# A silu of one column ahead of v's copy, and averages and means placed earlier in the prologue

### What is the reference?

```python
# block 1: normalized x through a shared 1x1 convolution and the two best of eight 3x3 experts
x = x + L0(_gn(x))       # L0: silu(gn(shared(x))) + sum over 2 experts of rw[k] * silu(gn(expert_k(x)))
# block 2: window attention (8x8 windows, 8 heads of 16) plus a 7x7 depthwise convolution of v
x = x + L1(_gn(x))       # L1: proj(softmax(q k^T / 4 + bias) v + dw(v)) + b
```

### What does the change do?

ScalarE gets a silu of one column into a scratch tile, directly ahead of v's copy in part 3 of each step that has silus. In the prologue GpSimd issues image 1's first expert weights ahead of y_affine(0), and x_affine(0) ahead of image 1's second expert rows; VectorE and TensorE take the second group means and average of images 0 and 1 one or a few places earlier.

```diff
+        warm = sb("warm", [C, 1])
@@ gpsimd, prologue
             form_xn(1)
             save_xn(1)
+            load_weights(1, 0)
             y_affine(0)
-            for k in range(TOP):
-                load_weights(1, k)
-                load_rows(1, k)
+            load_rows(1, 0)
+            load_weights(1, 1)
+            x_affine(0)
+            load_rows(1, 1)
             choose_affine(1)
             load_x(2)
-            x_affine(0)
             form_xn(2)
@@ scalar, step
                     if p == 3:
+                        if has2:
+                            act.activation(warm[:, :], power[:, 0:1], ACT.Silu)
                         if has1:
                             v_out(b + 1)
@@ vector, prologue
             for part in range(3):
                 residual(0, part)
+            group_means(0, 1)
             y_stats(1, 0)
-            group_means(0, 1)
             y_stats(1, 1)
@@
             for part in range(3):
                 residual(1, part)
+            group_means(1, 1)
             maxima(0, 0)
             y_stats(2, 0)
-            group_means(1, 1)
             maxima(0, 1)
@@ tensor, prologue
             average(0, 0, 3, AV16)
+            average(0, 1, 1, AV4)
             convolve(1, 1)
-            average(0, 1, 1, AV4)
             convolve(1, 2)
@@
             convolve(2, 0)
+            average(1, 1, 1, AV4)
             scores(0, 0)
-            average(1, 1, 1, AV4)
             scores(0, 1)
```

### What does the profiler show before the change?

One profiled execution on the slowest core, in us unless ns is written; L12 is line 12 of the kernel. 1 busy time (PEld: TensorE's weight loads), 2 busy tenths in 40 slices (PEclk: granted clock), 3 DMA queues, 4 the chain that ended last, 5 costly groups with the idle time before them and its releaser, 6 DMA issues.

```text
span 714.4 us, 19187 instructions
## 1 busy us (share of the span) xinstructions
PE 594.1 (83%) x6958; PEld 354.3 (50%) x6958; DVE 535.4 (75%) x967; ACT 453.3 (63%) x761; POOL 371.6 (52%) x599
## 2 busy tenths in 40 slices
PE   4417468898989898998989898998989898989891
PEld 3401133546556564655556564655656676544330
DVE  3862456698888988887988988888898878323791
ACT  2213375778677878778687877878687754446450
POOL 5145655766566766747666766756662201000282
PEclk9997575999999999999999999999999899999997
DMA  8822244647584655758484665758563344473294
GB/s 319 317 80 91 86 153 116 200 138 226 157 231 139 195 184 146 231 157 220 140 229 148 185 184 157 227 158 236 148 173 116 93 136 130 151 260 103 58 249 165
DMA packets 57603, 122.06 MB, mean 171 GB/s; under 512 B 12195, under 2 KB 29990, under 8 KB 57510
## 3 DMA queue, kind: packets, MB, share of 16 engines
q1 hardware_dynamic: 42982, 80.35, 36.7%
q0 software_dynamic: 13664, 37.35, 18.7%
q10 hardware_dynamic: 864, 3.15, 1.3%
HBM read 70.59 MB, written 41.81 MB: 157 GB/s over the span
## 4 chain that ended last, share of the span: by engine, by line
PE 48%; ACT 18%; issue 12%; DVE 9%; POOL 5%; DMA 4%; POOLq 2%; SPq 0%; DVEq 0%; ACTq 0%
PE g L1207 7%; PE g L1187 6%; ACT y L652 5%; PE pv L1272 5%; PE t L1257 5%; PE g L1391 4%; ACT vp L698 4%; DMA vt<-x 4%; PE g L1217 4%; PE s L1246 3%; PE t L1312 3%; PE g L1189 2%; PE g L1282 2%; PE s L1312 2%; PE s L1242 2%
## 5 line engine op out<-in xcount | busy, mean ns | idle before, releaser
L1000 DVE TENSOR_REDUCE mx<-s 128x8 f32<-128x512 f32 x128 | 86.9, 679 | 26.8 <-PE s L1246 26.6
L647 ACT ACTIVATE y<-g 128x512 f32<-128x512 f32 x96 | 55.7, 600 | 74.0 <-PE g L1189 62.9
L1257 PE MATMUL t<-ident,less 128*128 128x128 f32 x512 | 79.5, 279 | 15.5 <-ACT pt L719 15.5
L1004 DVE TENSOR_TENSOR less<-s,mx 128x512 f32<-128x512 f32 x128 | 88.5, 691 | 4.4
L1257 PEld LDWEIGHTS t<-ident,less 128*128 128x128 f32 x512 | 62.5, 146 | 44.2 <-issue 36.6
L1272 PE MATMUL pv<-vp,pt 128*64 128x34 f32 x2048 | 79.5, 222 | 5.2 <-DVE ot L1018 5.0
L719 ACT ACTIVATE pt<-t 128x512 f32<-128x512 f32 x128 | 74.8, 597 | 12.0 <-PE t L1257 10.8
L1187 PE MATMUL g<-xa,wsa 128*128 128x512 f16 x192 | 59.0, 420 | 27.0 <-DMA xb<-xs 14.9
L954 DVE BATCH_NORM_STATS2 st<-y 128x6 f32<-128x512 f32 x96 | 63.1, 684 | 23.6 <-ACT y L647 23.3
L1272 PEld LDWEIGHTS pv<-vp,pt 128*64 128x64 f32 x2048 | 71.4, 139 | 7.5 <-issue 3.8
L1207 PE MATMUL g<-xw,w 128*128 128x512 f32 x128 | 67.2, 649 | 2.5 <-ACT y L647 0.9
(11 more groups left out here) (179 smaller groups left out, 1302.3 us busy)
## 6 DMA issues: line engine op xcount, KB each, us to landing
xs<-xhl POOLq DMA_DIRECT2D x16, 578.0 KB, 3.5
vt<-x SPq DMA_DIRECT2D x4, 2048.0 KB, 17.5
xin<-x POOLq DMA_DIRECT2D x16, 512.0 KB, 6.8
sq_d<-qhl SPq DMA_DIRECT2D x32, 256.0 KB, 2.2
sk_d<-khl SPq DMA_DIRECT2D x32, 256.0 KB, 2.8
stack<-sk_d SPq DMA_DIRECT2D x64, 128.0 KB, 3.6
stack<-sq_d SPq DMA_DIRECT2D x64, 128.0 KB, 3.7
vt<-vst SPq DMA_DIRECT2D x128, 64.0 KB, 3.1
```

The lines of the kernel that those rows point to most:

```text
L1000: v.tensor_reduce(mx[:, p % 2, :], scored, AX.X, ALU.max).then_inc(sem["s_max"], 1)
L1004: v.tensor_tensor(less[:, p % 2, :].rearrange("p (h m) -> p h m", h=HEADS), scored, mx[:, p % 2, :].unsqueeze(2).to_broadcast([C, HEADS, T ...
L1257: last = nc.tensor.transpose(tbk[p % 2][:, C * i:C * i + C], less[:, p % 2, C * i:C * i + C], ident[:, :])
```

### What were the times without the change?

| | before |
|---|---|
| median of 3 runs | 714.65 us (714.18 to 719.37) |
| profiled execution, its own time | 716.12 us |
| its span in the profile | 714.4 us |
| TensorE busy | 594.1 us (83%) |
| VectorE busy | 535.4 us (75%) |
| ScalarE busy | 453.3 us (63%) |
| GpSimd busy | 371.6 us (52%) |
| mean granted TensorE clock | 0.951 of full speed |

### What did the forecast say?

The prediction took ScalarE to bound the kernel around the change in the steady steps. Its sum was 714.65 - 14.3 (steps) + 2.0 (prologue) = about 702 us, range 698 to 708.

### What happened to the run time?

Faster: a run takes 0.59% less time than it did.

| | before | after |
|---|---|---|
| median of 20 runs each | 716.31 us (714.18 to 722.84) | 712.85 us (707.96 to 718.35) |
| ratio after / before | | 0.9941 (95% interval 0.9919 to 0.9963) |
| profiled execution, its own time | 716.12 us | 711.36 us |
| its span | 714.4 us | 709.7 us |

The kernel is 0.6% faster, about 4 us, and not the 1.7% that were forecast; 712.85 us lies above the range of 698 to 708. The ratio is estimated without the few runs in a slower state of the chip, and is not the quotient of the two medians; differences called "about" so many us go by the ratios.

The account below looks back on a forecast made before the run.

Parts of the forecast that it names:

- The load lies on the path and fits into ScalarE's idle time: Steady steps: Silu's table load, 1.28 us, delays TensorE; with a one-column silu it moves into ScalarE's idle 1.43 us.
- the wait that was named for it: TensorE's 0.83 us wait before the convolution at 370.85, whose bank ScalarE's copies must clear.
- Each step gains about 1.1 us, 13 times, 14.3 us: Steps after the first: hiding the load gains 1.28 - 0.17, about 1.1 us each; 13 x 1.1 = 14.3 us.
- The first step gains nothing, because GpSimd binds there: First step: chain of waits runs through GpSimd, so 13 of the 14 steps that can gain were counted.
- The prologue costs 2 us: Prologue: x_affine(0) sends image 1's second expert rows out 2.8 us later; 2 us lost once.
- The strongest way to the other side: Steps: add_shared and residual stay bound by GpSimd, steps gain nothing; prologue's loss of 2 to 3 us remains, 717 us.

Follow-up runs that it names:

- the four experiments: Against the kernel before (716.01 us): steps' silu alone 709.88; new prologue alone 720.25; whole change with two VectorE statistics moved 702.98; kernel before with them moved 716.48.

### Why was the prediction wrong?

The main cause: hiding the table load freed ScalarE, but in each step VectorE's in-order list had only about 0.3 us to spare (one wait of 0.17 us within the stretch, and 0.15 us between its outputs and TensorE's need of them), and it took over as the limit: TensorE now waits 0.97 us a step for the outputs. Of the 1.41 us by which the silus start sooner behind v's copy, a step kept 0.53 (31.70 to 31.17 us). With two statistics of VectorE moved 1.27 us out of the way and nothing else touched, the step fell to 30.34 us and the kernel to 702.98 us; the same move on the kernel before left it at 716.48 against 716.01 us.

Point by point:

- **The load lies on the path and fits into ScalarE's idle time.** Right, and it fits better than forecast, though not by the wait that was named for it. TensorE's wait of 0.83 us ahead of the first expert's convolution is still there after the change, as long as before; what went was another wait of 0.83 us, ahead of transposes of the attention's scores, and 0.34 of the 0.53 us ahead of the shared convolution's second half. The idle time was 1.43 us, load and one-column silu take 1.28 + 0.20, yet v's copy starts as soon after TensorE's projection as before (1.25 us after its first matmul in both traces): the one-column silu (291.83 to 292.03) and v's copy (from 291.95) overlap by 0.08 us. The forecast had 0.17 us lost here. The Trainium skill, "ScalarE: Activation LUTs", section "What ACT_TABLE_LOAD costs", gives about 1283 ns for the load, which this trace shows for every one. It adds a drain of about 1380 ns to every switch; here v's copy ended at 359.33 and the load began at 359.35, so no drain is seen, and the measured 1.28 us decides.
- **Each step gains about 1.1 us, 13 times, 14.3 us.** This is the step that failed: a step gave 0.53 us. The size came from ScalarE and TensorE alone, the two that wait for each other around the load. VectorE's list was not followed through the same stretch. From the row maxima at 363.00 to the outputs at 376.23 it is 13.23 us long and holds one wait of 0.17 us, and TensorE needs its result at 376.38. Whatever came earlier on ScalarE could save some 0.3 us there; the other 0.2 us of the 0.53 came between these products and v's next projection, where TensorE needed 11.7 us instead of 11.9. The steps' silu alone, with the old prologue, measured 709.88 us: about 5.7 us for all steps, not 14.3. The saving read off ScalarE was there: with the two statistics moved in both kernels a step gains 31.71 - 30.34 = 1.37 us. The sum left out VectorE. It also began at 714.65 us, the median of three runs; that of twenty is 716.31.
- **The first step gains nothing, because GpSimd binds there.** The traces agree: after the change ScalarE waits 2.96 us in that step for GpSimd's coefficients, and VectorE 4.71 us for GpSimd's sum.
- **The prologue costs 2 us.** The mechanism was right: with x_affine(0) ahead of them, image 1's second expert's rows went out at 83.73 instead of 82.11, in an execution that was 1.4 us ahead, so 3.0 us later against 2.8 forecast. By the traces the prologue became 2.4 us longer on average, one execution for each of six kernels. Alone it measured 720.25 against 716.01 us, ratio 1.0061 (1.0032 to 1.009); the size lies between 1.5 and 4.4 us by different pairs of kernels, and is not settled closer, as 1.9 us of the difference of these two spans fall into the closing convolutions. The other half of the change works against the first.
- **The strongest way to the other side: GpSimd's shared sum holds the residual, so the steps gain nothing.** Not so in a regular step: VectorE's residual follows its own outputs without a wait (299.09 after ot), though GpSimd's sum ended only about 0.1 us before.

The sum that fits: 0.53 us a step gives back about 6 us, and the prologue takes 1.5 to 4.4 of them; measured was about 4 us less (0.9941, interval 0.9919 to 0.9963).

### What carries over to other kernels?

When a wait is taken off one engine, follow the list of every other engine through the same stretch and ask how much slack it has until its result is needed; the least of these slacks bounds the gain, not the length of what was hidden. An engine with 75% of the span busy can be without a gap exactly where it matters: in a regular step of the kernel before VectorE waited about 3 us in all, and 0.17 between the two points that counted. The Trainium skill, "Perfetto Trace Analysis", section "Identifying the Most-Contended Engine", takes the engine with the highest occupancy as the one to optimize first, and sets TensorE's matmul busy share aside as a measure. By that it is VectorE here, with 75% against 63% for ScalarE and 52% for GpSimd. The runs agree in part: VectorE did become the limit, but not by the amount of its work. Moving 1.27 us of work within its list, work that nobody needed yet, was worth nothing in the kernel before (716.48 against 716.01 us) and about 8 us after the change.

### What was not expected of the hardware?

In one step of the trace GpSimd stands 3.60 us at the issue of image 9's first expert weights, where the same issue shows 0.6 to 1.3 us in the other steps of the kernel before. It stands in all six traces at the same instruction and with the same length (3.59 or 3.60 us). GpSimd's timeline, before, and then after with the step ahead of it:

```profile
321.80 0.56 POOL L470 DMA_DIRECT2D wsa<-wa_d  x1 [3.60 <-issue]
```

```profile
286.99 0.56 POOL L471 DMA_DIRECT2D wsa<-wa_d  x1 [1.29 <-issue]
...
320.45 0.56 POOL L471 DMA_DIRECT2D wsa<-wa_d  x1 [3.60 <-issue]
```

The three step lengths around it came to 3.8 us more than three regular steps after the change, 1.7 more before, and 0.5 to 2.3 more in the four experiments, so some 2 us of the profiled execution's gain went there; what holds GpSimd, and why it costs so differently, was not tried.
